# Several node tiles in one visit to an accumulation bank, in a graph attention layer on eight cores

## The edit

The order of the visits for node tiles 1 to 58 is changed. Up to tile 15 it stays as it was. From tile 16 on two node tiles, and from tile 32 on four (three in the last run, tiles 56 to 58), form a run: each bank takes all node tiles of the run before TensorE goes to the next bank. In the first bank TensorE waits for each node tile's word and values just before it uses them, and the words of a run are freed one by one in the last bank. The matmuls themselves, their number and their operands stay, and the held tiles too.

```diff
+RUNS = tuple(range(1, 16)) + tuple(range(16, 32, 2)) + tuple(range(32, TILES - HELD, 4)) + (TILES - HELD,)
...
-            for j in range(TILES - HELD):
-                if j == 0:
-
-                    pe.wait_ge(first_half_ready, 1)
-                    pe.wait_ge(high_ready, 1)
-                    pe.wait_ge(chain_step, NORM_STEPS + PACK_STEPS)
-                    for t in range(OWN):
-                        if t == OWN // 2:
-                            pe.wait_ge(word_ready, 1)
-                        add(j, t, ("high",))
-                else:
-                    pe.wait_ge(word_ready, j + 1)
-                pe.wait_ge(value_ready, j + 1)
+            def add_run(first, end):
+
                 for t in range(OWN):
-                    last = add(j, t, ("rest",) if j == 0 else ("high", "rest"))
-                last.then_inc(word_used, 1)
+                    for j in range(first, end):
+                        if t == 0:
+                            pe.wait_ge(word_ready, j + 1)
+                            pe.wait_ge(value_ready, j + 1)
+                        last = add(j, t)
+                        if t == OWN - 1:
+                            last.then_inc(word_used, 1)
+
+            pe.wait_ge(first_half_ready, 1)
+            pe.wait_ge(high_ready, 1)
+            pe.wait_ge(chain_step, NORM_STEPS + PACK_STEPS)
+            for t in range(OWN):
+                if t == OWN // 2:
+                    pe.wait_ge(word_ready, 1)
+                add(0, t, ("high",))
+            pe.wait_ge(value_ready, 1)
+            for t in range(OWN):
+                last = add(0, t, ("rest",))
+            last.then_inc(word_used, 1)
+            for first, end in itertools.pairwise(RUNS):
+                add_run(first, end)
```

More of the change, by code:

```diff
@@ L18 @@
+import itertools
 import math
```

## What the kernel has to compute

```python
h = jnp.maximum(_layernorm(x, axis=-1), 0.0)
x = x + _L0_gnn_ref(adj, h, L0_gnn_W, L0_gnn_attn)

# _L0_gnn_ref(adjacency, features, W, attn):
h = features @ W
s1 = h @ a1
s2 = h @ a2
e = jax.nn.leaky_relu(s1[:, None] + s2[None, :], negative_slope=ALPHA)
e = jnp.where(adjacency > 0, e, NEG_BIG)
attention = jax.nn.softmax(e, axis=1)
h_prime = attention @ h
return jax.nn.elu(h_prime)
```

## Where the time went without the edit

| what | value |
|---|---|
| time, median of 3 runs | 210.87 us (210.8 to 211.11) |
| span of the profiled execution, slowest core | 209.4 us (all cores 206.7 to 209.4) |
| TensorE matmul busy | 196.5 us, 94% |
| VectorE busy | 168.8 us, 81% |
| ScalarE busy | 157.6 us, 75% |
| chain that ended last: TensorE's share | 77% of the span |
| share of the DMA from the adjacency | 9% of the span in that chain |
| mean granted TensorE clock, slowest core | 0.976 |

### Its profile

How to read it: one execution, slowest core, us unless ns; L and a number is a source line. 1 busy time by engine, 2 the same in 40 slices (tenths; PEclk the granted TensorE clock), 3 DMA queues, 4 the chain that set the end, 5 groups by cost and what they waited for, 6 DMA issues and landing times.

```text
span 209.4 us, 4686 instructions; the slowest of 8 cores (206.7 to 209.4 us)
## 1 busy us (share of the span) xinstructions
PE 196.5 (94%) x1686; PEld 172.6 (82%) x1686; DVE 168.8 (81%) x562; ACT 157.6 (75%) x364; POOL 0.9 (0%) x9
## 2 busy tenths in 40 slices
PE   8199999999999999999999999999999999999960
PEld 8189988788888888888888888888888888888840
DVE  0488989999999999999999999999999661144460
ACT  2587899999989989998999899899989000044430
POOL 1000000000000000000000000000000000000000
PEclk9759999999999999999999999999999999999996
DMA  4999999999969968998798699785500000001111
GB/s 45 349 300 350 330 296 332 319 329 344 316 222 280 322 235 293 255 294 315 213 355 247 235 315 280 263 316 191 205 11 3 0 0 3 0 28 50 52 50 34
DMA packets 7659, 43.86 MB, mean 209 GB/s; under 512 B 848, under 2 KB 1872, under 8 KB 2640
## 3 DMA queue, kind: packets, MB, share of 16 engines
q1 hardware_dynamic: 7632, 43.52, 64.0%
HBM read 42.47 MB, written 1.05 MB: 208 GB/s over the span
## 4 chain that ended last, share of the span: by engine, by line
PE 77%; DMA 9%; ACT 6%; SPq 2%; DVE 2%; issue 1%; DVEq 0%
PE acc L934 24%; PE acc L931 24%; PE acc L932 24%; DMA arena<-adj_columns 9%; PE acc L966 4%; ACT arena L396 3%; ACT arena L428 1%; PE acc L957 1%; ACT arena L445 1%; SPq L340 1%; SPq L337 1%; DVE arena L678 1%; ACT act_out L408 0%; SPq L344 0%; ACT act_out L414 0%
## 5 line engine op out<-in xcount | busy, mean ns | idle before, releaser
L934 PE MATMUL acc<-arena 128*128 128x257 f16 x512 | 139.5, 275 | 0.0
L931 PE MATMUL acc<-arena 128*128 128x257 f16 x512 | 138.7, 272 | 0.5 <-DVE arena L678 0.5
L932 PE MATMUL acc<-arena 128*128 128x257 f16 x512 | 139.0, 272 | 0.0
L678 DVE SCALAR_TENSOR_TENSOR arena<-r_bc,u_word,arena 128x1024 f32<-128x1024 f32 (+1 forms) x65 | 82.1, 1263 | 5.2 <-PE acc L934 4.3
L396 ACT ACTIVATE arena<-arena 128x1024 bf16<-128x1024 int32 x64 | 66.6, 1042 | 0.7 <-DMA arena<-adj_columns 0.7
L932 PEld LDWEIGHTS acc<-arena 128*128 128x128 f16 x512 | 49.6, 97 | 8.2
L931 PEld LDWEIGHTS acc<-arena 128*128 128x128 f16 x512 | 50.4, 98 | 7.0 <-DVE arena L678 0.8
L934 PEld LDWEIGHTS acc<-arena 128*128 128x128 f16 x512 | 49.7, 97 | 6.5
L445 ACT ACTIVATE arena<-arena,value_scale 128x256 f16<-128x256 f32 x64 | 30.2, 494 | 0.0
L618 DVE SCALAR_TENSOR_TENSOR dot_out<-arena,wa_bc 128x256 bf16<-128x256 f32 x72 | 29.3, 417 | 0.7 <-ACT wa_bc L450 0.7
L666 DVE SCALAR_TENSOR_TENSOR arena<-arena,value_scale 128x256 f16<-128x256 f32 x64 | 29.7, 475 | 0.0
(11 more groups left out here) (64 smaller groups left out, 99.4 us busy)
## 6 DMA issues: line engine op xcount, KB each, us to landing
arena<-adj_columns SPq DMA_DIRECT2D x32, 1024.0 KB, 7.7
arena<-x_nodes SPq DMA_DIRECT2D x7, 1024.0 KB, 10.4
x_own<-x_nodes SPq DMA_DIRECT2D x4, 256.0 KB, 7.1
out_rows<-out_rows_sb SPq DMA_DIRECT2D x8, 128.0 KB, 1.7
score_sb<-w_columns_attn SPq DMA_DIRECT2D x1, 258.0 KB, 7.5
w_sb<-w_rows SPq DMA_DIRECT2D x1, 256.0 KB, 13.0
```

The lines of the kernel that those rows point to most:

```text
L678: nc.vector.scalar_tensor_tensor(out=word[:, j % WORD_RING, rows], in0=r_bc[:, rows], scalar=u_word[:, j:j + 1], in1=mask[:, j % MASK_RING ...
L931: nc.tensor.matmul(sums, high, value_high, start=(j == 0), stop=False)
L932: last = nc.tensor.matmul(sums, rest, value_high, start=False, stop=False)
L934: last = nc.tensor.matmul(sums, high, value_rest, start=False, stop=(j == TILES - 1))
```

## Forecast, written ahead of the run

The prediction took TensorE to bound the kernel where the change acts. Bank changes were booked as 0 and no wait for words was expected, so the sum was 0 and the forecast 210.9 us, range 210.2 to 212.0 us.

## Timing with the edit

New time over old: 1.0022, so close to no change.

The kernel with the change takes 211.4 us (median of 10 runs, 211.0 to 211.78), the kernel before 210.88 us in its ten runs; the ratio is 1.0022 with a 95% interval of 1.0013 to 1.0031. It is slower by about 0.46 us (0.27 to 0.65).

A forecast was written before the change was run, and what follows sets the result against it.

The forecast's parts named there:

- TensorE sets the end: Where the change acts, TensorE is busy in nearly every slice from about 22 us to 195 us and bounds the kernel.
- A change of bank is worth nothing: Tiles 16 to 58: 224 changes of accumulation bank go, at most about 2 ns each, under 0.5 us, booked as 0.
- The words are ready when a run begins, and VectorE's extra waits lie off the path: At tiles 16 and 32, 18 and 36 words are done as needed: no TensorE wait, narrowly; VectorE waits more, off the path.
- The sum is 0: matmuls follow one another as fast as before: Over the whole change, no matmul is removed, bank changes are booked as 0 and no word wait follows: 0 in all.
- The strongest way to slower: On the slowest core the lead is one word shorter; TensorE waits about 1.3 us, giving 212.2 us; slower had chance 0.23.
- the margin of 0.5 us: Upper estimate for the 224 changes of bank removed, at most about 2 ns each: under 0.5 us, booked as 0.

## Looking back

### Why the prediction was nearly right, and what it missed

A visit is the three matmuls of one node tile in one accumulation bank, a step the time from the start of one matmul to the start of the next. The held tiles are the last five, of which each bank takes all in a row in both kernels.

The main cause of the measured outcome, 0.46 us slower: the new order lets an odd node tile's visit follow that of the even tile just ahead of it in memory 168 times on each core from tile 16 to 58, where the old order did so 21 times. By the layout of 1032 bytes a tile, the odd tile's high values then begin in the same 16-byte stretch in which the even tile's rest values, read just before, end. Each time the step from the visit's first to its second matmul takes 112.6 ns in place of 109.2 ns. With 0.10 us given back in the steps out of odd tiles, that is 0.40 us, the same on every core: the stretch from tile 16 to 32 grew from 42.50 to 42.66 us, and the one from there to the held tiles from 71.76 to 72.00 us. With a tile's values padded from 1032 to 1040 bytes and the new order kept, the longer steps were 109.2 ns again and the two stretches took 42.51 and 71.74 us, as with the old order. With both halves of a tile's values (high and rest) padded to 528 bytes, old and new order ran alike, 42.24 and 71.28 us.

- **TensorE sets the end.** Right. TensorE had 92% of the chain that ended last after the change, and 0.40 us in its pace became about 0.46 us in the time.
- **A change of bank is worth nothing.** Right. With the new order of tiles but another bank at every visit, the stretches took the same 42.66 and 72.00 us as with runs in one bank.
- **The words are ready when a run begins, and VectorE's extra waits lie off the path.** Right. The prediction reckoned 18 words done when tile 16 begins and 36 when tile 32 begins, just as many as the runs need. After the change 18 were done on every core, and then 36 on one and 37 on seven. TensorE waited for none, while on the slowest cores VectorE's wait for free slots grew from 4.3 to 6.3 us and it began its last word at 175.9 us in place of 171.7 us, still 4 us before the held part.
- **The sum is 0: matmuls follow one another as fast as before.** This is the step that failed. The prediction priced the 224 changes of bank that go, and nothing else that the order of the visits could touch. Over four visits the held tiles had already shown 0.335 us a visit in the new order, against 0.332 us in the old one. The prediction took the 3 ns as within the rounding, because it asked of the held tiles only whether a change of bank saves time. They answered more than that: they already ran in the order that the change spreads. In ns stamps those four visits took 333.6 ns each, where the 344 visits from tile 16 to 58 took 332.1 ns; so the stamps gave the sign, and the rounded times overstated it. The true difference was 1.2 ns for each of the 344 visits, 0.40 us, that is 0.2% of the kernel. It lies inside the margin of 0.5 us that the prediction booked as 0, but on the other side.
- **The strongest way to slower.** The prediction named a wait of 1.3 us for a word. Slower came another way, without any wait.

The range of 210.2 to 212.0 us holds the measured 211.4 us because the loss is small, not because the prediction had priced it.

What the cause rests on: taking the tiles of a run of four in the order 0, 2, 1, 3 brought the second stretch back from 72.00 to 71.76 us, and an odd tile that followed another tile than its lower neighbour took 109.2 to 109.5 ns for the step that had taken 112.6 ns. So neither an odd tile's offset nor reaching a new tile costs by itself. The Trainium skill, SBUF — State Buffer, Specifications, gives 16-byte cachelines with a penalty for crossing to a new one. The size agrees with the runs here: only those pairs pay in which one read begins in the 16 bytes in which the last one ended. The sign doesn't follow from what that section states, since what costs here is to begin in the line just read, not in a new one. What the memory does in those 3.4 ns no run shows.

### What to carry to other kernels

When a change reorders matmuls that run without a gap, look where each one's moving values begin against where the last one's ended, not only which bank it fills; pad the halves so that they share no 16 bytes, here worth 0.54%, which the order could not win. Before pricing a new order, look for a part of the old kernel that already runs in it, and read its pace finely enough that 1 ns in 330 shows.

### What the runs showed of the hardware that was not expected

- Visits that stay in one accumulation bank and visits that change it every time run at the same pace: 42.66 and 72.00 us for 128 and 216 visits either way.
- A step of 257 fp16 columns at the full clock took 109.2, 112.6 or 113.5 ns by where the values lie. In every visit the rest values begin in the 16 bytes in which the high values end, and the step after that matmul took 113.5 ns. With 1040 bytes a tile, where the rest values begin 520 bytes in and the high values still end in the same 16 bytes, it stayed at 113.7 ns; with 528 bytes a half it was 110.0 ns. This fits the same cause, but the steps of 109.2 ns rose to 110.0 ns with that padding, and why is open.
- The Trainium skill, TensorE: Matmul & The Clock Gate, section "Wait — 56ns, not 53.3ns?", gives columns ÷ 2.4 GHz and about 2.5 ns for a step; for 257 columns that is an estimate of 109.6 ns. The shortest steps agree to 0.4 ns (109.2 ns); the steps of 112.6 and 113.5 ns lie above it.
